# Gated delta rule: state increments on the whole TensorE array, and the inverse's corner blocks four pairs at a time

## The chip, the cores and the metric

One core of one Trainium2 chip runs one program. The metric is the device time in microseconds; the kernel before took 4512.85 us (median of three runs, 4510.68 to 4514.79). The change touches one stage of a two-layer network, the gated delta net, and one loop of that stage above all.

## What is computed

The stage is the reference's chunked gated delta rule: 4 batch rows x 512 tokens, 16 key heads of width 128, each with a group of 2 value heads, chunks of 64 tokens. Cut to what matters:

```
attn = -(k_beta k^T * decay), strictly lower;  attn = (I - attn)^-1 by rows     # 64 x 64 in each chunk
value_corrected = attn @ (v*beta);   k_cumdecay = attn @ (k*beta*g_exp)
for c in chunks:
    v_prime = value_corrected[c] - k_cumdecay[c] @ state
    out     = (q[c] @ state) * g_exp + intra[c] @ v_prime
    state   = state * g_exp_last + (k[c] * k_decay_all[c])^T @ v_prime          # the increment
```

`state` is 128 x 128 for each value head. The inverse of a 64 x 64 block is put together from two 32 x 32 inverses on its diagonal and a corner, which is the product of the upper left inverse, the lower left block of the matrix and the lower right inverse: two products of 32 x 32 blocks for each chunk and value head.

## The kernel before, in words

`delta_heads` goes through 64 visits: for each of 16 key heads (g) the 4 batch rows (b). A visit holds both value heads of the group (head 0 in partitions 0 to 63, head 1 in 64 to 127) and 8 chunks. Work is laid into 24 slots for each visit, three for each chunk: `rec(j, n)` is the recurrence of visit j, `back(j+1, n)` prepares the next visit, and `output(q, step)` finishes halves of visits. All engines walk through the same 24 slots, each with its own part, in program order, and wait for each other by semaphores. There is no scheduler: the order in the code is the order on the engine.

The recurrence of chunk c, named below by what it writes:

- slot 3c: TensorE multiplies keys with the state (L2227, for `UU`) and scaled queries with the state (L2230). VectorE makes `UU` (L2466).
- slot 3c+1: TensorE multiplies by the inverse `UBD` (L2240); ScalarE scales the result into `VP`, which is v_prime (L2338).
- slot 3c+2: TensorE makes the two heads' increments, keys `KD` times `VP` (L2245), and adds the intra-chunk part (L2250, `ITB`). VectorE updates the state `S` (L2474, or L2471 in chunk 0). The next chunk's L2227 waits for `S`.

So v_prime, increment, state and the next chunk form one chain through three engines, and TensorE's other work lies in the slots between: the value projections of the next visit (L2154), its gate projections (L2175), transposes (L2167, L2211, L2264) and the output projection (L2272).

What the change touches: `KD[i][hrows(h), c, :]` holds the keys scaled by a decay, made by ScalarE chunk by chunk in slots 5, 6, 11 and 12 (L2304). In slots 12 and 13 TensorE makes the first corner product, head 0 and then head 1, 8 chunks each (L2189, `CT` with `TT`, both 32 rows); ScalarE copies it to `ZS` in slot 14 (L2325); in slots 15 and 16 follows the second product (L2200), and in slot 17 ScalarE copies it into `UBD` (L2331). Head 1 uses the bank `BO`, which the output projection uses too. GpSimd scales queries (`QS`, L2410) and takes roots (`RM`, L2415). SyncE issues all loads of the next visit as soon as the visit before has ended. Every fourth visit (b = 2) ScalarE turns a tile of inverses, `TO`, in slot 18 (L2371).

fp32 matmuls run in two passes, so each counts as two MATMUL records.

Of the kernel before, what the change touches and what calls it, by code (L numbers as in the profile page):

```python
# [1557 lines left out]
NGE, BRN, KDEC, RINV, QEPS, GEL0, GEL1 = range(7)  # L1558
# [3 lines left out]
def delta_gates(nc, name, BA, W, C, GALL, GB, CW, grows, gerows):  # L1562
# [3 lines left out]
    with Stage(nc, name) as s:  # L1566
        def grid(n):
# [446 lines left out]
def delta_heads(nc, name, X, XT, GALL, CW, gerows, kq_d, it_d, l_d, uq_d, tq_d, W, C):  # L2014


    with Stage(nc, name) as s:
# [44 lines left out]
        lower = lambda h: slice(h * CHUNK + HB, (h + 1) * CHUNK)  # L2062

        @blk.sync
        def _(sp):
# [76 lines left out]
        def _(pe):  # L2142
            pe.wait_ge(filled, 5)

            def back(i, n):
# [12 lines left out]
                if n in (4, 8):  # L2158
# [131 lines left out]
        def _(act):  # L2290
            act.wait_ge(filled, 5)

            def back(i, n):
# [363 lines left out]
```

## Time and profile before

| | us |
|---|---|
| median of the runs | 4512.85 |
| the profiled execution, span | 4510.6 |
| around the span, of the median | 2.2 |
| `delta_heads`, from its first memset to its last `VP` | 1977.5 to 4011 |
| a visit with b = 0, 1 or 3 | 30.8 to 31.0 |
| a visit with b = 2 (with `TO`) | 33.8 |
| PE, DVE, ACT, POOL busy, share of the span | 90%, 59%, 50%, 15% |

Read the stage by the timeline of one visit: at 64 visits, 0.1 us in a visit is 6.4 us in the whole. A busy PE is not PE at its peak. A timeline row with `x4` runs from the start of its first instruction to the end of its last, and instructions overlap, so what a row costs the engine is the distance to the next row's start.

### The profile page before, as it was taken

Reading aid. Unit: us, or ns where it says so; the run is one execution under the profiler, and the core shown is the slowest. Engines: PE = TensorE matmul, PEld = TensorE weight load, DVE = VectorE, ACT = ScalarE, POOL = GpSimd, SP = SyncE. Lnnn points to the kernel's source line nnn. Section 1 sums busy time; section 2 is a strip of 40 time slices with the busy share of each in tenths; the row PEclk is TensorE's granted clock in tenths of the full one; section 3 lists DMA queues with packets and bytes.
Section 4 is the critical chain, followed back from the end, with each engine's and each line's share of the span. In section 5 each row is a group of like instructions: output and inputs, shape, how many; then the busy total and the mean of one; then the engine's idle time right before and its main releaser. Section 6 shows DMA issues by size and latency. Waiting matters only on the chain. (4 is left out here: it accounts for less than half of the span.)

```text
span 4510.6 us, 78839 instructions
## 1 busy us (share of the span) xinstructions
PE 4071.9 (90%) x27906; PEld 2727.9 (60%) x27906; DVE 2672.1 (59%) x7005; ACT 2269.5 (50%) x6185; POOL 658.7 (15%) x570
## 2 busy tenths in 40 slices
PE   7879988888896899979999999999999999978778
PEld 4555545555554566656666766666666666664444
DVE  4653467777634799856666665555666665532532
ACT  3541156666412566645555656555565655533122
POOL 0010000000000344421111111111111111111311
PEclk9879998989897999989999999999999999989879
DMA  2010100000100765553232332323232232212102
GB/s 74 1 32 1 46 1 2 2 2 2 32 1 15 203 230 204 209 166 88 65 85 68 78 87 71 87 72 86 68 83 70 75 87 72 74 53 86 37 24 87
DMA packets 402210, 318.95 MB, mean 71 GB/s; under 512 B 289248, under 2 KB 339104, under 8 KB 399776
## 3 DMA queue, kind: packets, MB, share of 16 engines
q1 hardware_dynamic: 398752, 305.53, 23.2%
q0 software_dynamic: 3072, 8.39, 0.6%
q8 instruction: 228, 3.74, 0.3%
q14 instruction: 158, 1.29, 0.1%
HBM read 195.94 MB, written 117.88 MB: 70 GB/s over the span
## 5 line engine op out<-in xcount | busy, mean ns | idle before, releaser
L2338 ACT ACTIVATE d_heads_VP<-d_heads_chain,d_GALL 128x128 f32<-128x128 f32 x512 | 187.6, 366 | 666.4 <-PE d_heads_chain L2240 664.8
L2474 DVE SCALAR_TENSOR_TENSOR d_heads_S<-d_heads_S,d_GALL,d_heads_chain 128x128 f32<-128x128 f32 x768 | 232.5, 344 | 436.2 <-PE d_heads_chain L2245 436.2
L598 ACT ACTIVATE b_heads_PR<-b_heads_sc,b_heads_NM 128x384 f32<-128x384 f32 (+3 forms) x512 | 272.5, 534 | 200.3 <-DVE b_heads_NM L666 200.3
L2415 POOL TENSOR_TENSOR d_heads_RM<-d_heads_MS,d_heads_mhalf 128x4 f32<-128x4 f32 x128 | 130.3, 1018 | 1204.3 <-DVE d_heads_MS L2487 1204.3
L1956 DVE SCALAR_TENSOR_TENSOR d_front_CY<-d_front_proj,d_CW,d_front_CY 128x511 f32<-128x511 f32 (+2 forms) x384 | 271.9, 745 | 46.3 <-ACT d_front_CY L1867 41.7
L2452 DVE SCALAR_TENSOR_TENSOR d_heads_CY<-d_heads_value,d_CW,d_heads_CY 128x511 f32<-128x511 f32 (+2 forms) x384 | 284.7, 742 | 22.3 <-ACT d_heads_CY L2298 20.4
L2154 PE MATMUL d_heads_value<-all_XT,d_heads_WVZ 128*128 128x512 f32 x512 | 271.2, 613 | 17.3 <-POOL d_heads_UBD L2396 17.3
L2272 PE MATMUL d_heads_projected<-d_heads_WO,d_heads_OT 128*128 128x256 f32 x1024 | 276.5, 394 | 0.7 <-ACT d_heads_OT L2357 0.7
L2466 DVE SCALAR_TENSOR_TENSOR d_heads_UU<-d_heads_chain,d_GALL,d_heads_VB 128x128 f32<-128x128 f32 x448 | 156.6, 350 | 193.5 <-PE d_heads_chain L2227 193.5
L2175 PE MATMUL d_heads_value<-d_heads_WVZ,all_XT 128*128 128x256 f32 x1024 | 269.9, 386 | 0.6 <-DVE d_heads_CY L2452 0.6
L2245 PE MATMUL d_heads_chain<-d_heads_VP,d_heads_KD 64*128 64x128 f32 x1792 | 220.4, 323 | 54.0 <-ACT d_heads_VP L2338 54.0
L546 PEld LDWEIGHTS b_heads_tp<-all_ident,b_heads_PR 128*128 128x128 f32 x1280 | 155.5, 154 | 169.7 <-ACT b_heads_PR L598 133.2
L2227 PE MATMUL d_heads_chain<-d_heads_S,d_heads_KQ 128*64 128x128 f32 x1792 | 249.5, 302 | 8.6 <-DVE d_heads_S L2474 2.6
L546 PE MATMUL b_heads_tp<-all_ident,b_heads_PR 128*128 128x128 f32 x1280 | 221.2, 308 | 38.3 <-DVE b_heads_PT L678 26.5
L1825 PE MATMUL d_front_proj<-all_XT,d_front_WKQ 128*128 128x512 f32 x512 | 236.7, 606 | 15.1 <-DMA d_front_WKQ<-w_d_qkvz 15.1
L2250 PE MATMUL d_heads_output<-d_heads_VP,d_heads_ITB 128*128 128x128 f32 x1024 | 244.2, 320 | 0.0
L2245 PEld LDWEIGHTS d_heads_chain<-d_heads_VP,d_heads_KD 64*128 64x128 f32 x1792 | 134.9, 184 | 176.8 <-ACT d_heads_VP L2338 163.5
L537 PE MATMUL b_heads_sc<-b_QKT,b_heads_QM 32*128 32x128 f32 (+3 forms) x1024 | 225.7, 519 | 13.1 <-DVE b_heads_QM L634 5.4
L2410 POOL TENSOR_TENSOR d_heads_QS<-d_heads_KQ,d_heads_GE 128x512 f32<-128x512 f32 x128 | 162.6, 1271 | 511.8 <-PE d_heads_output L2250 505.7
L2230 PE MATMUL d_heads_output<-d_heads_S,d_heads_QS 128*64 128x128 f32 x1792 | 227.0, 282 | 0.0
L2227 PEld LDWEIGHTS d_heads_chain<-d_heads_S,d_heads_KQ 128*64 128x64 f32 x1792 | 126.8, 137 | 158.7 <-DVE d_heads_S L2474 56.5
L2321 ACT ACTIVATE d_heads_SZ<-d_heads_value 64x256 f32<-64x256 f32 x512 | 193.4, 378 | 13.0 <-PE d_heads_value L2175 1.5
(347 smaller groups left out, 8918.1 us busy)
## 6 DMA issues: line engine op xcount, KB each, us to landing
d_kq<-d_front_KQ SPq DMA_DIRECT2D x64, 768.0 KB, 4.6
d_heads_KQ<-d_kq SPq DMA_DIRECT2D x64, 768.0 KB, 4.9
d_heads_GE<-d_gerows SPq DMA_DIRECT2D x128, 256.0 KB, 5.4
d_front_GR<-d_grows SPq DMA_DIRECT2D x32, 512.0 KB, 6.4
d_it<-d_front_LI SPq DMA_DIRECT2D x64, 256.0 KB, 2.1
d_l<-d_front_LI SPq DMA_DIRECT2D x64, 256.0 KB, 3.9
d_heads_ITB<-d_it SPq DMA_DIRECT2D x128, 128.0 KB, 2.7
d_heads_WVZ<-w_d_qkvz SPq DMA_DIRECT2D x32, 256.0 KB, 6.4
```

The costliest lines, as they stand in the source:

```text
L546: mm = nc.tensor.transpose(TP[j][:, k * P:(k + 1) * P], PR[p % 3][j][:, k * P:(k + 1) * P], C.ident[:, :])
L598: nc.scalar.activation(PR[p % 3][j][:, 0:width(p)], SC[p % 2][j][:, 0:width(p)], ACT.Exp, bias=NM[:, u % 2, t, slot:slot + 1], scale=-1.0 ...
L1825: mm = nc.tensor.matmul(FB[2 * (i % 2) + c][:, :], WKQ[:, k, g, col:col + HD], XT[:, k, b * SEQ:(b + 1) * SEQ], start=(k == 0), stop=(k == ...
L1956: stt(y, FB[2 * (i % 2) + c][:, 0:SEQ - j], CW[:, n, 3 - j:4 - j], y, ALU.mult, ALU.add).then_inc(convstep if j < 3 else convs, 1)
L2154: mm = nc.tensor.matmul(BV[h][:, :], w[:, k, h * HD:(h + 1) * HD], XT[:, k, b * SEQ:(b + 1) * SEQ], start=(k == 0), stop=(k == KT - 1))
L2175: mm = nc.tensor.matmul(BV[t // 2][:, (t % 2) * DM:(t % 2 + 1) * DM], XT[:, k, b * SEQ + t * P:b * SEQ + (t + 1) * P], w[:, k, 2 * HD:4 * HD],
L2227: mm = nc.tensor.matmul(R[0][hrows(h), 0:HD], kq[:, c, 0, :], S[:, h, :], start=True, stop=True)
L2245: mm = nc.tensor.matmul(R[h][:, HD:2 * HD], KD[i % 2][hrows(h), c, :], VP[c % 2][hrows(h), :], start=True, stop=True)
L2250: mm = nc.tensor.matmul(inter, ITB[i % 2][:, c, :], VP[c % 2][:, :], start=(c == 0), stop=True, skip_group_check=True)
L2272: mm = nc.tensor.matmul(BO[:, t * DM:(t + 1) * DM], OT[:, h, t * P:(t + 1) * P], WO[g % 2][:, h, :], start=(h == 0), stop=(h == 1))
L2452: stt(y, BV[h][:, 0:SEQ - j], CW[:, 2 * HK + 2 * g + h, 3 - j:4 - j], y, ALU.mult, ALU.add).then_inc(convstep if j < 3 else convs, 1)
L2474: stt(S[:, h, :], S[:, h, :], gate(i, GEL0 + h, c), R[h][:, HD:2 * HD], ALU.mult, ALU.add).then_inc(su, 1)
```

## The change

Keys for the increments are now kept twice, once for each head, over all 128 partitions, with the decay of the other head's rows set to zero (a table with zeros is made once in `delta_gates`). An increment is then a product over all 128 rows with the whole of `VP`. ScalarE copies the turned keys unscaled, four chunks at once, to `KR`; GpSimd multiplies them by the decays. For the corners, pairs of (head, even or odd chunk) sit as four 32 x 32 blocks on the diagonal of one 128 x 128 weight that is zero elsewhere (`CT`, then `ZS`), so that one matmul makes four blocks: 4 matmuls with 32 columns in slot 12, 4 with 64 columns in slot 15 (`UL`, a tile of its own), all in bank `BT`. Loads come in smaller pieces: 4 for each of `TT`, `UL` and `CT`, where there were 2 of `TT` and 2 of `CT`.

On TensorE, between the query product of chunk 4 and the key product of chunk 5 in a middle visit (`turned` is bank BT, `projected` is BO, `chain` the recurrence's banks), the kernel before has

```order
L2230 MATMUL d_heads_output<-d_heads_S,d_heads_QS 64x128 x2
L2189 MATMUL d_heads_turned<-d_heads_TT,d_heads_CT 32x32 x8
L2240 MATMUL d_heads_chain<-d_heads_UU,d_heads_UBD 128x128
L2189 MATMUL d_heads_projected<-d_heads_TT,d_heads_CT 32x32 x8
L2245 MATMUL d_heads_chain<-d_heads_VP,d_heads_KD 128x128 x2
L2250 MATMUL d_heads_output<-d_heads_VP,d_heads_ITB 128x128
L2175 MATMUL d_heads_value<-d_heads_WVZ,all_XT 128x256 x2
L2227 MATMUL d_heads_chain<-d_heads_S,d_heads_KQ 64x128 x2
```

and the changed kernel, with its own line numbers,

```order
L2242 MATMUL d_heads_output<-d_heads_S,d_heads_QS 64x128 x2
L2205 MATMUL d_heads_turned<-d_heads_TT,d_heads_CT 128x32 x4
L2253 MATMUL d_heads_chain<-d_heads_UU,d_heads_UBD 128x128
L2260 MATMUL d_heads_chain<-d_heads_VP,d_heads_KD 128x128 x2
L2265 MATMUL d_heads_output<-d_heads_VP,d_heads_ITB 128x128
L2196 MATMUL d_heads_value<-d_heads_WVZ,all_XT 128x256 x2
L2239 MATMUL d_heads_chain<-d_heads_S,d_heads_KQ 64x128 x2
```

Between `UU`'s product (L2240, L2253) and the increments (L2245, L2260) nothing is left; the first corner product stands ahead of `UU`'s product as a whole. In chunk 5 the second one (L2200, now L2212) moves in the same way, and there the gate projection is missing as well. On ScalarE, from `VP` of chunk 1 to what follows `VP` of chunk 3 in a middle visit, the kernel before has

```order
L2338 ACTIVATE d_heads_VP<-d_heads_chain,d_GALL 128x128
L2352 ACTIVATE d_heads_YN<-d_heads_YO,d_heads_RM 128x128 x2
L2304 ACTIVATE d_heads_KD<-d_heads_turned,d_GALL 128x128 x2
L2352 ACTIVATE d_heads_YN<-d_heads_YO,d_heads_RM 128x128 x2
L2304 ACTIVATE d_heads_KD<-d_heads_turned,d_GALL 128x128 x2
L2338 ACTIVATE d_heads_VP<-d_heads_chain,d_GALL 128x128
L2311 ACTIVATE d_heads_VV<-d_heads_CY 128x8x64
L2357 COPY d_heads_OT<-d_heads_projected 128x4x2x64
L2321 ACTIVATE d_heads_SZ<-d_heads_value 64x2x128 x4
L2338 ACTIVATE d_heads_VP<-d_heads_chain,d_GALL 128x128
L2311 ACTIVATE d_heads_VV<-d_heads_CY 128x8x64
L2304 ACTIVATE d_heads_KD<-d_heads_turned,d_GALL 128x128 x4
```

and the changed kernel

```order
L2351 ACTIVATE d_heads_VP<-d_heads_chain,d_GALL 128x128
L2365 ACTIVATE d_heads_YN<-d_heads_YO,d_heads_RM 128x128 x2
L2318 COPY d_heads_KR<-d_heads_turned 128x512
L2365 ACTIVATE d_heads_YN<-d_heads_YO,d_heads_RM 128x128 x2
L2351 ACTIVATE d_heads_VP<-d_heads_chain,d_GALL 128x128
L2324 ACTIVATE d_heads_VV<-d_heads_CY 128x8x64
L2370 COPY d_heads_OT<-d_heads_projected 128x4x2x64
L2334 ACTIVATE d_heads_SZ<-d_heads_value 64x2x128 x2
L2318 COPY d_heads_KR<-d_heads_turned 128x512
L2334 ACTIVATE d_heads_SZ<-d_heads_value 64x2x128 x2
L2351 ACTIVATE d_heads_VP<-d_heads_chain,d_GALL 128x128
L2324 ACTIVATE d_heads_VV<-d_heads_CY 128x8x64
```

Eight scaled copies to `KD` become two plain copies to `KR`, the second of them earlier, between the two halves of `SZ`. On GpSimd, whose order in a visit was `QS`, `RM`, `QS`, `RM`, four multiplications from `KR` to `KD` stand behind the second `QS` (slots 6 and 10).

The diff, cut to its core:

```diff
+            for h in range(GROUPS):
+                nc.gpsimd.memset(GALL[:, :, :, KDEC0 + h, :], 0.0).then_inc(cleared, 1)
...
-                nc.scalar.copy(place(GALL, KDEC, c2, h), of(kd, c2, h)).then_inc(placed, 1)
+                nc.scalar.copy(place(GALL, KDEC0 + h, c2, h), of(kd, c2, h)).then_inc(placed, 1)
...
-        KD, VB, SZ = (ring(n, [P, NCH, HD]) for n in ("KD", "VB", "SZ"))
+        VB, SZ = (ring(n, [P, NCH, HD]) for n in ("VB", "SZ"))
+        KR = ring("KR", [P, 4, HD])
+        KD = ring("KD", [P, NCH, GROUPS, HD])
         ITB, UBD = ring("ITB", [P, NCH, P]), ring("UBD", [P, NCH, P])
-        CT, TT = ring("CT", [P, NCH, HB]), ring("TT", [P, NCH, HB])
-        ZS = s.sb("ZS", [P, NCH, HB])
+        CT, TT = ring("CT", [P, NCH // 2, P]), ring("TT", [P, NCH // 2, HB])
+        UL = ring("UL", [P, NCH // 2, 2 * HB])
+        ZS = s.sb("ZS", [P, NCH // 2, P])
...
+        corner = [(h, par, slice((2 * h + par) * HB, (2 * h + par + 1) * HB)) for h in range(GROUPS) for par in range(2)]
...
+                for h, par, rows in corner:
+                    sp.dma_start(TT[i % 2][rows, :, :], half(tq_d[g], h, 0, par)).then_inc(ctl[i % 2], 16)
+                for h, par, rows in corner:
+                    sp.dma_start(UL[i % 2][rows, :, par * HB:(par + 1) * HB], half(uq_d[g], h, 1, par)).then_inc(ull[i % 2], 16)
...
-                if n in (12, 13):
-                    h = n - 12
-                    bank = (BT, BO)[h]
-                    if h == 0:
-                        pe.wait_ge(kds, 8 * i + 8)
-                        pe.wait_ge(ctl[i % 2], 64 * (i // 2 + 1))
-                    elif i >= 2:
-                        pe.wait_ge(added, 2 * (i - 1))
-                    for c in range(NCH):
-                        mm = nc.tensor.matmul(bank[lower(h), c * HB:(c + 1) * HB], CT[i % 2][upper(h), c, :],
-                                              TT[i % 2][upper(h), c, :], start=True, stop=True)
+                if n == 12:
+                    pe.wait_ge(krs, 2 * i + 2)
+                    pe.wait_ge(ctl[i % 2], 128 * (i // 2 + 1))
+                    for m in range(NCH // 2):
+                        mm = nc.tensor.matmul(BT[:, m * HB:(m + 1) * HB], CT[i % 2][:, m, :], TT[i % 2][:, m, :],
+                                              start=True, stop=True)
                     mm.then_inc(zl, 1)
-                if n in (15, 16):
-                    h = n - 15
-                    bank = (BT, BO)[h]
-                    if h == 0:
-                        pe.wait_ge(ubl[i % 2], 64 * (i // 2 + 1))
-                    pe.wait_ge(zc, 2 * i + h + 1)
-                    rows = lower(h)
-                    for c in range(NCH):
-                        mm = nc.tensor.matmul(bank[upper(h), 256 + c * HB:256 + (c + 1) * HB], ZS[rows, c, :],
-                                              UBD[i % 2][rows, c, rows.start:rows.stop], start=True, stop=True)
+                if n == 15:
+                    pe.wait_ge(ull[i % 2], 64 * (i // 2 + 1))
+                    pe.wait_ge(zc, 2 * i + 2)
+                    for m in range(NCH // 2):
+                        mm = nc.tensor.matmul(BT[:, 256 + 2 * m * HB:256 + 2 * (m + 1) * HB], ZS[:, m, :], UL[i % 2][:, m, :],
+                                              start=True, stop=True)
                     mm.then_inc(um, 1)
...
+                    if c == 0:
+                        pe.wait_ge(kds, 4 * (i + 1))
                     if c < NCH - 1:
                         for h in range(GROUPS):
-                            mm = nc.tensor.matmul(R[h][:, HD:2 * HD], KD[i % 2][hrows(h), c, :], VP[c % 2][hrows(h), :],
+                            mm = nc.tensor.matmul(R[h][:, HD:2 * HD], KD[i % 2][:, c, h, :], VP[c % 2][:, :],
...
-                    if q % 2 == 0 and q // 2 + 1 < VISITS:
-                        pe.wait_ge(uc, 2 * (q // 2 + 1) + 2)
...
-                if n in (5, 6, 11, 12):
-                    q = n // 10
+                if n in (5, 9):
+                    q = n // 9
                     act.wait_ge(ktr, 2 * i + q + 1)
-                    for c in range(4 * q + 2 * (n % 2 == q % 2), 4 * q + 2 * (n % 2 == q % 2) + 2):
-                        nc.scalar.activation(KD[i % 2][:, c, :], BT[:, (c % 4) * P:(c % 4 + 1) * P], ACT.Copy,
-                                             scale=gate(i, KDEC, c)).then_inc(kds, 1)
+                    if i > 0:
+                        act.wait_ge(kds, 4 * (i - 1) + 2 * q + 2)
+                    nc.scalar.copy(KR[q][:, :, :], BT[:, :].rearrange("p (c n) -> p c n", c=4)).then_inc(krs, 1)
...
+                    act.wait_ge(zl, i + 1)
                     for h in range(GROUPS):
-                        act.wait_ge(zl, 2 * i + h + 1)
-                        nc.scalar.copy(ZS[lower(h), :, :], (BT, BO)[h][lower(h), 0:256].rearrange("p (c n) -> p c n", c=NCH)
-                                       ).then_inc(zc, 1)
+                        nc.scalar.copy(ZS[hrows(h), :, h * CHUNK:h * CHUNK + HB],
+                                       BT[hrows(h), 0:P].rearrange("p (m n) -> p m n", m=NCH // 2)).then_inc(zc, 1)
...
+                if n in (6, 10):
+                    q = n // 10
+                    pool.wait_ge(krs, 2 * i + q + 1)
+                    for h in range(GROUPS):
+                        decay = GALL[:, i // BATCH, i % BATCH, KDEC0 + h, 4 * q:4 * q + 4].unsqueeze(2).broadcast_to([P, 4, HD])
+                        nc.gpsimd.tensor_tensor(KD[i % 2][:, 4 * q:4 * q + 4, h, :], KR[q][:, :, :], decay, ALU.mult
+                                                ).then_inc(kds, 1)
```

## Rows read from the trace of the kernel before

**Rows 1.** Timeline of TensorE, chunk 0 of a visit (start us, us, engine, line, operation, count).

```profile
2664.46 0.38 PE L2240 MATMUL d_heads_chain<-d_heads_VB,d_heads_UBD 128*128 128x128 f32 x2
2664.68 1.02 PE L2154 MATMUL d_heads_value<-all_XT,d_heads_WVZ 128*128 128x512 f32 x2
2665.64 0.49 PE L2245 MATMUL d_heads_chain<-d_heads_VP,d_heads_KD 64*128 64x128 f32 x4
2666.06 0.49 PE L2250 MATMUL d_heads_output<-d_heads_VP,d_heads_ITB 128*128 128x128 f32 x2
2666.38 1.02 PE L2154 MATMUL d_heads_value<-all_XT,d_heads_WVZ 128*128 128x512 f32 x2
```

**Rows 2.** Timeline of TensorE, chunks 4 to 7 of the same visit.

```profile
2680.94 0.69 PE L2189 MATMUL d_heads_turned<-d_heads_TT,d_heads_CT 32*32 32x32 f32 x16
2681.56 0.49 PE L2240 MATMUL d_heads_chain<-d_heads_UU,d_heads_UBD 128*128 128x128 f32 x2
...
2684.30 0.44 PE L2227 MATMUL d_heads_chain<-d_heads_S,d_heads_KQ 128*64 128x128 f32 x4
...
2685.51 0.49 PE L2240 MATMUL d_heads_chain<-d_heads_UU,d_heads_UBD 128*128 128x128 f32 x2
...
2686.54 0.49 PE L2245 MATMUL d_heads_chain<-d_heads_VP,d_heads_KD 64*128 64x128 f32 x4
...
2687.48 0.58 PE L2227 MATMUL d_heads_chain<-d_heads_S,d_heads_KQ 128*64 128x128 f32 x3
...
2690.06 0.49 PE L2245 MATMUL d_heads_chain<-d_heads_VP,d_heads_KD 64*128 64x128 f32 x4
...
2691.00 0.58 PE L2227 MATMUL d_heads_chain<-d_heads_S,d_heads_KQ 128*64 128x128 f32 x3
...
2694.51 1.02 PE L2154 MATMUL d_heads_value<-all_XT,d_heads_WVZ 128*128 128x512 f32 x2
```

**Rows 3.** Timeline of VectorE, state update after chunk 5.

```profile
2687.08 0.61 DVE L2474 SCALAR_TENSOR_TENSOR d_heads_S<-d_heads_S,d_GALL,d_heads_chain 128x128 f32<-128x128 f32 x2 [1.13 <-PE d_heads_chain L2245]
```

**Rows 4.** Timeline of TensorE, front stage: one column streamed for each 128 x 128 weight.

```profile
1806.73 1.95 PE L1836 MATMUL d_front_ssq<-d_front_ones,d_front_SQ 128*128 128x1 f32 x16
1808.53 1.96 PE L1825 MATMUL d_front_proj<-all_XT,d_front_WKQ 128*128 128x512 f32 x4
```

**Rows 5.** Timeline of ScalarE, same visit, chunks 5 and 6.

```profile
2686.03 0.37 ACT L2338 ACTIVATE d_heads_VP<-d_heads_chain,d_GALL 128x128 f32<-128x128 f32 x1 [0.40 <-PE d_heads_chain L2240]
...
2688.34 0.36 ACT L2331 COPY d_heads_UBD<-d_heads_projected 32x256 f32<-32x256 f32 x1
```

**Rows 6.** Timeline of ScalarE, the next visit (b = 2), v_prime of chunk 6.

```profile
2722.10 0.37 ACT L2338 ACTIVATE d_heads_VP<-d_heads_chain,d_GALL 128x128 f32<-128x128 f32 x1
```

**Rows 7.** Timeline of TensorE, that visit, chunk 6 and the next visit.

```profile
2722.52 0.49 PE L2245 MATMUL d_heads_chain<-d_heads_VP,d_heads_KD 64*128 64x128 f32 x4 [1.58 <-ACT d_heads_VP L2338]
...
2728.32 1.02 PE L2154 MATMUL d_heads_value<-all_XT,d_heads_WVZ 128*128 128x512 f32 x2
```

**Rows 8.** Granted clock and busy times behind that wait (stretch, length, engines, PEclk, DMA).

```profile
2723.30:2726.50 3.20, 3.20 (x17) 2.65 (x16) 1.30 (x4) 0.16 (x1) 0.00 (x0) 0.50 0.00 0
```

**Rows 9.** Timeline of ScalarE, four of the 15 copies to TO.

```profile
2341.00 1.94 ACT L2371 COPY d_heads_TO<-d_heads_INV 128x1024 f32<-128x1024 f32 x1
...
2467.68 1.93 ACT L2371 COPY d_heads_TO<-d_heads_INV 128x1024 f32<-128x1024 f32 x1
...
3730.44 1.93 ACT L2371 COPY d_heads_TO<-d_heads_INV 128x1024 f32<-128x1024 f32 x1
...
3856.74 1.94 ACT L2371 COPY d_heads_TO<-d_heads_INV 128x1024 f32<-128x1024 f32 x1
```

**Rows 10.** Timeline of GpSimd, second query scaling of the visit.

```profile
2669.37 1.27 POOL L2410 TENSOR_TENSOR d_heads_QS<-d_heads_KQ,d_heads_GE 128x512 f32<-128x512 f32 x1
```

**Rows 11.** Timeline of VectorE, the inverse step issued while it runs.

```profile
2669.85 1.05 DVE L1715 TENSOR_TENSOR d_heads_TMP<-d_heads_INV 128x234 f32<-128x234 f32 x1
```

**Rows 12.** Timeline of GpSimd, memsets at the start of the stage.

```profile
1977.55 1.84 POOL L2396 MEMSET d_heads_ITB<- 128x1024 f32 x2
```

More of the change, by code:

```diff
@@ L1557 @@
 SLOTS = 3 * NCH
-NGE, BRN, KDEC, RINV, QEPS, GEL0, GEL1 = range(7)
+NGE, BRN, KDEC0, KDEC1, RINV, QEPS, GEL0, GEL1 = range(8)
+KINDS = 8
 BETA, GSUM = range(2)
@@ L1575, in delta_gates @@
         bank, rbank, ebank = s.ps("bank"), s.ps("rows_bank"), s.ps("rows_exp_bank")
-        ld, steps, acts, made, st, lld, gd, turned, rows, placed = (s.sem(n) for n in (
-            "loaded", "dve_step", "act_step", "summed", "stored", "last_loaded", "g", "turned", "rows", "placed"))
+        ld, steps, acts, made, st, lld, gd, turned, rows, placed, cleared = (s.sem(n) for n in (
+            "loaded", "dve_step", "act_step", "summed", "stored", "last_loaded", "g", "turned", "rows", "placed", "cleared"))
         blk = s.block()
@@ L1590, in delta_gates, with _ @@
         pairs = [(c2, h) for c2 in range(2) for h in range(GROUPS)]
+        @blk.gpsimd
+        def _(pool):
+            for h in range(GROUPS):
+                nc.gpsimd.memset(GALL[:, :, :, KDEC0 + h, :], 0.0).then_inc(cleared, 1)
         @blk.sync
@@ L2047, in delta_heads @@
         kql = [s.sem(f"kq_loaded{r}") for r in range(3)]
-        gel, ubl, itl, ctl, wvz = ([s.sem(f"{n}{r}") for r in range(2)] for n in (
-            "ge_loaded", "u_loaded", "it_loaded", "c_loaded", "wvz_loaded"))
-        (const, filled, invl, diag, inv, turned, ust, wol, wos, proj, taps, convstep, convs, silus, ktr, kds, vtr, vbs, zmm,
+        gel, ubl, itl, ctl, ull, wvz = ([s.sem(f"{n}{r}") for r in range(2)] for n in (
+            "ge_loaded", "u_loaded", "it_loaded", "c_loaded", "u_lower_loaded", "wvz_loaded"))
+        (const, filled, invl, diag, inv, turned, ust, wol, wos, proj, taps, convstep, convs, silus, ktr, krs, kds, vtr, vbs, zmm,
          zs, zl, zc, um, uc, qs, kss, uu, vp, vpc, st, su, oi, yo, rowsq, ms, rms, yn, ot, otc, op, added) = (
@@ L2062, in delta_heads @@
         lower = lambda h: slice(h * CHUNK + HB, (h + 1) * CHUNK)
+        zeroed = (*ITB, *UBD, *CT, *UL, ZS)
+        FILLS = 1 + len(zeroed)
+        corner = [(h, par, slice((2 * h + par) * HB, (2 * h + par + 1) * HB)) for h in range(GROUPS) for par in range(2)]
         @blk.sync
@@ L2089, in block, with half @@
                                    [[HB, HB], [HB * HB, NCH], [1, HB]])
+                def half(x, h, k, par):
+                    return bass.AP(x.tensor, x.offset + (b * 32 + h * 16 + k * 8 + par) * HB * HB,
+                                   [[HB, HB], [2 * HB * HB, NCH // 2], [1, HB]])
+                for h, par, rows in corner:
+                    sp.dma_start(TT[i % 2][rows, :, :], half(tq_d[g], h, 0, par)).then_inc(ctl[i % 2], 16)
+                for h, par, rows in corner:
+                    sp.dma_start(UL[i % 2][rows, :, par * HB:(par + 1) * HB], half(uq_d[g], h, 1, par)).then_inc(ull[i % 2], 16)
                 for h in range(GROUPS):
-                    sp.dma_start(TT[i % 2][upper(h), :, :], block(tq_d[g], h, 0)).then_inc(ctl[i % 2], 16)
                     for k, rows in ((1, lower(h)), (0, upper(h))):
@@ L2096, in load_visit @@
                 x = l_d[i]
+                for h, par, rows in corner:
+                    src = bass.AP(x.tensor, x.offset + h * CHUNK * SEQ + par * CHUNK + HB,
+                                  [[SEQ, HB], [2 * CHUNK, NCH // 2], [1, HB]])
+                    sp.dma_start(CT[i % 2][rows, :, rows.start:rows.stop], src).then_inc(ctl[i % 2], 16)
                 for h in range(GROUPS):
-                    src = bass.AP(x.tensor, x.offset + h * CHUNK * SEQ + HB, [[SEQ, HB], [CHUNK, NCH], [1, HB]])
-                    sp.dma_start(CT[i % 2][upper(h), :, :], src).then_inc(ctl[i % 2], 16)
                     sp.dma_start(ITB[i % 2][hrows(h), :, h * CHUNK:(h + 1) * CHUNK],
@@ L2142, in _ @@
         def _(pe):
-            pe.wait_ge(filled, 5)
+            pe.wait_ge(filled, FILLS)
             def back(i, n):
@@ L2394, in _ @@
             nc.gpsimd.memset(mhalf[:, :], -0.5).then_inc(filled, 1)
-            for x in (*ITB, *UBD):
+            for x in zeroed:
                 nc.gpsimd.memset(x[:, :, :], 0.0).then_inc(filled, 1)
```

20 lines of the change are left out of this document (11 added, 9 removed).

## The prediction

> **What bounds the kernel now.** The 40 slices show one stage, the gated delta net, over nearly half of the span with TensorE at 9 tenths; the costliest groups are nearly all its own, and the chain that ended last covers too little to help. So I read the timeline of one visit, first TensorE, then the two engines that it waits for. The reader is to see two kinds of stretch. In chunk 0 [rows 1] TensorE never waits: each row starts where the one before leaves off, so what is taken out there comes off the visit. In chunks 5 and 6 [rows 2] it keeps pace with the chain: the key product at 2687.48 starts 0.40 after the state update at 2687.08 [rows 3], as soon as the first head's state is written. There only the chain counts.
>
> **Prices, from distances between starts.** A full 128 x 128 pass costs 0.11: the pair at 2664.46 is 0.22 before its successor [rows 1]. Two passes of 512 columns behind it last 0.96 before the increments, where the same form starts its successor 0.86 later in an undisturbed run of full passes (2 x 512/128 x 0.107); so 0.10 goes at the entry into the half-height increments. These take 0.42, and the full pair behind them 0.32 instead of 0.22: 0.10 at the exit [rows 1]. Increments and their borders: 0.10 + 0.42 + 0.10 = 0.62. Whole-array increments are four full passes, 0.43, with no border. Where TensorE is the bound, 0.2 (0.62 - 0.43) goes per chunk.
>
> Where it waits for v_prime the same edit costs. Half-height: 0.54 from the first increment (2686.54) to the state update (2687.08) [rows 2, 3]. Whole-array: one uncovered weight load (0.10, as at the exit above), then four passes of 0.107 one behind the other; the last starts at 0.43 and by a single pass's length (0.38 - 0.11 = 0.27, [rows 1]) ends at 0.70; with the same 0.05 of handover the update starts at 0.75. So +0.21 on the chain.
>
> The Trainium skill (TensorEngine Tiling, Theoretical Speedup) says that 64-row tiling brings up to 2x, which speaks against this change: by it the array work doubles from 0.21 to 0.43, and seven increments in 64 visits would cost 96 us. The row above has both borders in it, and with them the account turns to 0.2 in favour.
>
> **Corners.** Before: 16 records of 32 x 32 take 0.62 (2680.94 to 2681.56), four times per visit [rows 2]. After: 8 passes with 128-column weights, twice. How long such a pass takes with only 32 or 64 columns to stream, no row of this stage shows; the nearest is the front stage, one column on a 128 x 128 weight, 16 records in 1.80, 0.1125 each [rows 4]: the weight sets the pace. I take 0.11, eight in 0.90; from below 0.03 each, the 32 x 32 rate (0.52/16).
>
> The Trainium skill (TensorEngine Tiling, Instruction Overhead) puts a matmul of few columns at about 60 cycles; an estimate at the granted 2.4 GHz is 0.025 us each, 0.2 for eight. By it the corners alone would save 2.1 us per visit of TensorE time. Rows 4 show four times that price.
>
> **The visit after, chunk by chunk.**
>
> Chunks 0, 2, 3: other work covers v_prime. -0.2 each. Of chunk 0's, half is lost again in chunk 1, whose state update stands behind an inverse step of 1.05 on VectorE that ends (2670.90) 0.26 after GpSimd's query scaling does (2670.64, [rows 10, 11]); I read it as held up by GpSimd, and that ending moves only by half as much. Together -0.5.
>
> Chunk 4: counted from the first corner, the v_prime product started at 0.62; now its passes come behind nine weight times, at 1.0 and 1.1 instead of 0.73 and 0.84, so 0.27 later. `VP` started 0.52 after the product (2685.51 to 2686.03, [rows 2, 5]), so now at 1.41; it takes 0.37, and the increments follow 0.05 behind it (2722.10 + 0.37 to 2722.52, [rows 6, 7]): 1.83. Then 0.54 increments, 0.22, the gate projection 0.86 and a border of 0.10: next key product at 3.55; before 2684.30 - 2680.94 = 3.36. +0.19. TensorE stands idle some 0.6 between product and increments, since head 1's corner no longer lies there.
>
> Chunk 5: no projection behind it, so the chain decides: corner at 0.59, increments at 0.59 + 1.83, state +0.75, key product +0.40: 3.57, before 3.18 [rows 2]. +0.39.
>
> Chunk 6: the turned values now wait for both copies to `UBD`, which end 2.67 after `VP` of chunk 5 began (2686.03 to 2688.70, [rows 5]). That `VP` begins at 0.59 + 1.41 = 2.0 in chunk 5, so the copies end 1.10 into chunk 6, transposes start at 1.15; +0.49 for them, +0.42 to `VP`, +0.42 to the increments, +0.75, +0.40: 3.63, before 3.52. +0.11. Chunk 7 has no increment.
>
> Sum: -0.5 + 0.69 = +0.2 per visit, 13 us over 64.
>
> **What costs nothing.** ScalarE gets lighter, but none of the removed copies stands just ahead of a late `VP`, so nothing is gained by it. GpSimd, at 15% of the span, gets four products of 1.27 at most [rows 10], 5.1 us in a visit of 31; `KD` is ready half a visit ahead. They can hold up inverse steps on VectorE as in rows 11, up to 0.65 each; state updates of chunks 2 and 3 have some 0.6 of slack there, and with none the price would be 0.65 on one chunk in 40 visits, 26 us. Loads: eight more issues at 0.6 at most delay the rest by 5 us; corners are needed 17 us after, keys a visit after. Prologue: memsets of 1280 more columns plus `ZS`, at 0.92 for 1024 [rows 12], +1.6. Last visit, without covering work: seven chains, +1.4.
>
> **The clock takes part.** Every fourth visit `VP` waits for the copy to `TO`; TensorE stands for 1.58 [rows 7], and behind it the granted clock falls to 0.50, 1.2 GHz [rows 8]. From the increments of chunk 6 to the next visit it takes 5.80 there [rows 7] instead of 4.45 [rows 2]: 1.35 lost, 15 times. The copies to `TO` come 126.68 apart early and 126.30 late [rows 9]; the spacing settles, though the groups of four visits are alike from the start. I read this as a lock: the loss depends on where the low stretch falls on the work, and it settles where group plus loss keeps step with the clock's own rhythm. Then a group longer by 0.8 slides until the loss is 0.8 smaller, and the spacing stays. It can absorb 1.35 at most, 0.34 per visit.
>
> **Forecast: no change, 4518.** 4512.85 (2.25 over the profiled span, as the profiled execution has around it) + 1.6 + 1.4 + 2 for sliding into the new lock. Own range 4506 to 4528.
>
> **Rivals.**
>
> *Slower, 0.34.* The uncovered v_prime in chunks 4 to 6 decides, and the lock doesn't absorb it: +13 with the loss unchanged; with VectorE held up as priced, +39. Time 4529 to 4555, 4537 as a middle. For: idle TensorE beside a chain that is longer by 0.21 in every waiting chunk. Against: rows 9. It decides from +0.34 per visit on, or from +0.15 if there is no lock.
>
> *Faster, borders alone, 0.14.* The chain has slack that I count as full, in chunks 4 to 6, through earlier copies on ScalarE: -0.5 x 64 = -32, 4484. For: ScalarE works in chunks 4 to 6 almost without a gap, and is relieved. Against: 2687.08 to 2687.48.
>
> *Faster, cheap corners, 0.05.* At 0.03 per pass the product of v_prime comes 0.64 (8 x 0.08) earlier than in the forecast, in chunks 4 and 5 each: +0.2 - 1.3 = -1.1 per visit, 70 us, 4443. For: the 32 x 32 records [rows 2]. Against: rows 4.
>
> *A lower clock, 0.05.* The idle stretches of chunks 5 and 6, together some 1.4 us, bring in every visit what 1.58 brings in one of four [rows 7, 8]: 48 x 1.35 = +65, 4580. Against: they lie apart, with work in between.
>
> **Numbers.** Within 0.2% (9 us, about what a measurement of this kernel can tell from no change): the forecast, 0.42. Faster by more: the two rivals and a tail, 0.20. Slower by more: 0.38. The range leaves out the cheap corners and half of the other faster case below, the clock case and the end of the slower one above: 4476 to 4550.
>
> **What would show it.** Increments at about 0.43 from start to successor in chunks 0, 2 and 3, with 0.22 behind them. Corner passes at 0.11. ScalarE's `VP` as TensorE's releaser in chunks 4 and 5, with idle near 0.6. State updates 0.75 behind the first increment where it waits. `TO` spacing still 126.3. Wrong if `TO` spacing falls under 125.7 or rises over 126.9, if corner passes are well under 0.1, or if granted clock falls more often than once in four visits.

## The result, and the profile after

The changed kernel takes 4543.7 us (median of 4, 4540.0 to 4547.5), the kernel before 4513.8 beside it: ratio 1.0056, 95% interval 1.0037 to 1.0075. It is slower by some 25 us by the ratio, 30 by the medians: inside the range, and the rival "slower" came true, not the forecast. The profiled execution has a span of 4538.2, 27.6 more.

Visits with the same b agree to 0.02 us in all but a handful of cases, so chunks can be compared across kernels. The table gives the distance from one v_prime product to the next, the median over the ordinary visits (b = 0, 1, 3), in us; so the first corner product, which stands ahead of chunk 4's v_prime product, counts in row 3, and the second in row 4. The last row is the mean of whole visits without the first one; it is a little over the sum of a column where chunk 1 is longer with b = 1 (before: 4.57, elsewhere 4.44). Columns from "increments" on are experiments.

| chunk | before | after | increments | corners | split | all, SZ later |
|---|---|---|---|---|---|---|
| 0 | 4.43 | 4.25 | 4.25 | 4.43 | 4.25 | 4.25 |
| 1 | 4.44 | 4.66 | 4.66 | 4.45 | 4.65 | 4.45 |
| 2 | 4.01 | 3.95 | 3.95 | 4.01 | 3.94 | 3.94 |
| 3 | 4.09 | 4.22 | 3.92 | 4.39 | 3.68 | 3.68 |
| 4 | 3.95 | 4.18 | 3.97 | 4.16 | 3.57 | 3.57 |
| 5 | 3.41 | 3.75 | 3.52 | 3.75 | 3.80 | 3.31 |
| 6 | 3.41 | 3.33 | 3.33 | 3.12 | 3.33 | 3.12 |
| 7 | 3.03 | 3.03 | 3.03 | 3.03 | 3.03 | 3.03 |
| visit, mean | 30.83 | 31.38 | 30.64 | 31.39 | 30.28 | 29.44 |

TensorE of the changed kernel, timeline of chunk 0 (against [rows 1]):

```profile
2672.39 0.38 PE L2253 MATMUL d_heads_chain<-d_heads_VB,d_heads_UBD 128*128 128x128 f32 x2
2672.61 1.02 PE L2175 MATMUL d_heads_value<-all_XT,d_heads_WVZ 128*128 128x512 f32 x2
2673.47 0.61 PE L2260 MATMUL d_heads_chain<-d_heads_VP,d_heads_KD 128*128 128x128 f32 x4
2673.92 0.39 PE L2265 MATMUL d_heads_output<-d_heads_VP,d_heads_ITB 128*128 128x128 f32 x2
2674.14 1.02 PE L2175 MATMUL d_heads_value<-all_XT,d_heads_WVZ 128*128 128x512 f32 x2
```

The increments start 0.86 behind the projection instead of 0.96, take 0.45, and the pair behind them 0.22: both borders are gone, 0.18 for the chunk (4.43 to 4.25).

The same view, chunks 4 to 6 (against [rows 2]):

```profile
2688.55 1.08 PE L2205 MATMUL d_heads_turned<-d_heads_TT,d_heads_CT 128*128 128x32 f32 x8
2689.46 0.47 PE L2253 MATMUL d_heads_chain<-d_heads_UU,d_heads_UBD 128*128 128x128 f32 x2
2690.39 0.71 PE L2260 MATMUL d_heads_chain<-d_heads_VP,d_heads_KD 128*128 128x128 f32 x4 [0.46 <-ACT d_heads_VP L2351]
...
2692.12 0.44 PE L2239 MATMUL d_heads_chain<-d_heads_S,d_heads_KQ 128*64 128x128 f32 x4
...
2692.70 1.10 PE L2212 MATMUL d_heads_turned<-d_heads_UL,d_heads_ZS 128*128 128x64 f32 x8
2693.64 0.44 PE L2253 MATMUL d_heads_chain<-d_heads_UU,d_heads_UBD 128*128 128x128 f32 x2
2694.54 0.71 PE L2260 MATMUL d_heads_chain<-d_heads_VP,d_heads_KD 128*128 128x128 f32 x4 [0.46 <-ACT d_heads_VP L2351]
...
2695.70 0.58 PE L2239 MATMUL d_heads_chain<-d_heads_S,d_heads_KQ 128*64 128x128 f32 x3 [0.22 <-DVE d_heads_S L2494]
...
2696.93 0.63 PE L2223 MATMUL d_heads_turned<-all_ident,d_heads_VV 128*128 128x128 f32 x4 [0.33 <-ACT d_heads_UBD L2344]
2697.39 0.39 PE L2253 MATMUL d_heads_chain<-d_heads_UU,d_heads_UBD 128*128 128x128 f32 x2
...
2699.39 0.58 PE L2239 MATMUL d_heads_chain<-d_heads_S,d_heads_KQ 128*64 128x128 f32 x3 [0.22 <-DVE d_heads_S L2494]
```

Eight corner passes hold the product back by 0.91 and 0.94 (0.11 to 0.12 each), and behind it TensorE now waits 0.46 for `VP`, twice. The state update of chunk 5, VectorE:

```profile
2695.29 0.61 DVE L2494 SCALAR_TENSOR_TENSOR d_heads_S<-d_heads_S,d_GALL,d_heads_chain 128x128 f32<-128x128 f32 x2 [1.52 <-PE d_heads_chain L2260]
```

It starts 0.75 behind the first increment (2694.54), where before it was 0.54 [rows 2, 3].

In the third visit of each four, `VP` of chunk 6 still waits for the copy to `TO`. TensorE, two of these visits:

```profile
2731.16 0.71 PE L2260 MATMUL d_heads_chain<-d_heads_VP,d_heads_KD 128*128 128x128 f32 x4 [1.58 <-ACT d_heads_VP L2351]
...
2859.81 0.71 PE L2260 MATMUL d_heads_chain<-d_heads_VP,d_heads_KD 128*128 128x128 f32 x4 [1.58 <-ACT d_heads_VP L2351]
```

Busy times behind each wait (stretch, length, PE, PEld, DVE, ACT, POOL, granted clock, DMA share, GB/s):

```profile
2733.00:2736.40 3.40, 3.40 (x15) 2.77 (x12) 1.04 (x2) 0.37 (x1) 0.00 (x0) 0.50 0.00 0
2861.10:2864.50 3.40, 3.40 (x25) 2.96 (x25) 1.80 (x4) 0.37 (x1) 0.55 (x1) 1.00 0.00 0
```

The wait is the same 1.58 as in [rows 7], but the clock fell to 0.50 (1.2 GHz) behind only 5 of the 15, where before it fell behind all. Such a group of four visits takes 128.65, one without the fall 127.04; before, 126.29.

So the 27.6 are: +21.6 from the first v_prime product of the first visit to that of the last (0.57 on average in each of 48 visits, less 0.39 in each of the 15 third visits that wait for the copy), +1.3 in the last visit (22.2 to 23.5), and +4.7 outside. Outside, 2.7 come ahead of the stage, in code that the change touches only by two memsets and by where copies go, and show in the granted clock. Busy times near the start of the front stage, before, then after:

```profile
1490.00:1500.00 10.00, 9.54 (x48) 7.63 (x49) 6.91 (x10) 5.48 (x9) 0.00 (x0) 0.83 0.78 259
```

```profile
1490.00:1500.00 10.00, 10.00 (x37) 7.91 (x38) 5.41 (x8) 3.69 (x6) 0.00 (x0) 0.53 0.78 250
```

Granted 0.53 instead of 0.83. Over all profiles of this study the first memset of the stage scatters from 1977.5 to 1989.5, and the time behind the last v_prime product from 497.4 to 503.8 (500.4 before, 503.4 after), so I count neither as the change's.

### The profile page after: what moved, and what is told of

Its sections match the earlier page's. It is cut to its first block and busy times, and to the rows that moved or that the text cites. A ratio compares the mean times of both kernels' runs of the same rounds, so it can differ in the third digit from the quotient of the medians.

```text
span 4538.2 us, 73275 instructions
## 1 busy us (share of the span) xinstructions
PE 3994.9 (88%) x24834; PEld 2768.7 (61%) x24834; DVE 2714.9 (60%) x7005; ACT 2192.9 (48%) x5801; POOL 935.2 (21%) x833
## 5 line engine op out<-in xcount | busy, mean ns | idle before, releaser
L2260 PE MATMUL d_heads_chain<-d_heads_VP,d_heads_KD 128*128 128x128 f32 x1792 | 299.1, 289 | 113.0 <-ACT d_heads_VP L2351 112.0
L2260 PEld LDWEIGHTS d_heads_chain<-d_heads_VP,d_heads_KD 128*128 128x128 f32 x1792 | 249.0, 190 | 205.6 <-ACT d_heads_VP L2351 195.3
L2430 POOL TENSOR_TENSOR d_heads_KD<-d_heads_KR,d_GALL 128x512 f32<-128x512 f32 x256 | 273.7, 1089 | 245.0 <-ACT d_heads_KR L2318 245.0
L1722 DVE TENSOR_TENSOR d_heads_TMP<-d_heads_INV 128x30 f32<-128x30 f32 (+14 forms) x450 | 231.1, 513 | 2.6
```

Source lines behind the costliest of these rows:

```text
L2260: mm = nc.tensor.matmul(R[h][:, HD:2 * HD], KD[i % 2][:, c, h, :], VP[c % 2][:, :], start=True, stop=True)
L2430: nc.gpsimd.tensor_tensor(KD[i % 2][:, 4 * q:4 * q + 4, h, :], KR[q][:, :, :], decay, ALU.mult).then_inc(kds, 1)
```

## The experiments

Two questions: which part costs what, and what the clock has to do with it.

**Increments alone.** The kernel before with `KR`, the padded `KD` and the whole-array increments.

```diff
- R[h][:, HD:2 * HD], KD[i % 2][hrows(h), c, :], VP[c % 2][hrows(h), :]
+ R[h][:, HD:2 * HD], KD[i % 2][:, c, h, :], VP[c % 2][:, :]
```

> The kernel before with the whole-array increments alone (padded keys per head, made by GpSimd), the corners as they were. Chain theory: chunks 0 and 3 gain 0.18 us, chunk 2 only some 0.06 because the state update stands just behind, and chunks 1, 5 and 6, where the increments wait for v_prime, lose 0.21 each; chunk 4 is even. Ordinary visits go from 30.8 to 30.9-31.1 us, the kernel to 4505-4525 us, less if the clock falls more seldom than before. GpSimd theory (its four products hold VectorE up): the loss follows the products, ordinary visits 31.3, 4540. Corner theory (the corners cost it all): 30.3-30.6 in a visit, 4485-4500.

4504.5 us, ratio 0.9972 (0.9962 to 0.9982): this half of the change is faster by itself, by 0.3%. Chunks 0 to 3 came as the chain theory has them, but the visit takes 30.64, under its 30.9 to 31.1: chunk 5 loses 0.11 instead of 0.21, and chunk 6 gains 0.08. By the visit the corner theory, 30.3 to 30.6, comes nearer; by the time the chain theory does, 4505 at its lower end.

**Corners alone.** The changed kernel with half-height increments.

```diff
- KD[i % 2][:, c, h, :], VP[c % 2][:, :],
+ KD[i % 2][hrows(h), c, h, :], VP[c % 2][hrows(h), :],
```

> The changed kernel with half-height increments, read from the same padded keys: only the shape of the increments is undone, GpSimd's products and the new corners stay. Chain theory: 0.18 us is lost again in chunks 0 and 3, 0.06 in chunk 2, and 0.21 comes back in chunks 1, 5 and 6: ordinary visits 31.1-31.2 instead of 31.37, 4515-4535 us. GpSimd theory: visits stay at 31.3-31.4. Corner theory: visits at 31.5 or more, since only the increments' gain is given up, 4550.

4543.6, 1.0060 (1.0046 to 1.0073); visits 31.39, missed by the chain and the corner theory, 0.2 and 0.1 off. The corners cost 0.56 per visit beside half-height increments (30.83 to 31.39) and 0.74 beside whole-array ones (30.64 to 31.38): the 0.19 that the increments gain is lost once the new corners stand beside them. TensorE in chunk 5 shows where:

```profile
2699.07 0.49 PE L2260 MATMUL d_heads_chain<-d_heads_VP,d_heads_KD 64*128 64x128 f32 x4 [0.46 <-ACT d_heads_VP L2351]
...
2700.02 0.58 PE L2239 MATMUL d_heads_chain<-d_heads_S,d_heads_KQ 128*64 128x128 f32 x3
...
2701.47 0.63 PE L2223 MATMUL d_heads_turned<-all_ident,d_heads_VV 128*128 128x128 f32 x4 [0.54 <-ACT d_heads_UBD L2344]
```

The key product comes 0.21 earlier than with whole-array increments, and the turned values wait 0.54 for the copies to `UBD` instead of 0.33: chunk 5 takes 3.75 either way. The GpSimd theory's figure fits this kernel, but it had 31.3 for increments alone as well, which has the same products and takes 30.64: it falls.

**Copy to `TO` later, in both kernels.**

```diff
- if n == 18 and b == 2 and g + 1 < HK:
+ if n == 19 and b == 2 and g + 1 < HK:
```

> The changed kernel with the copy to TO put behind VP of chunk 6 instead of ahead of it. Stall theory: the third visit of four becomes an ordinary one (31.4 instead of 32.9 or 34.5 us), granted clock no longer falls in the stage, TO copies 125.5 us apart; 15 x 2.1 = 32 us off, 4512. Lock theory (the clock keeps its own rhythm): low stretches come somewhere else, spacing stays near 127, 4535-4545.

> The kernel before with the same move of the copy to TO. Stall theory: four visits take 123.2-123.4 us instead of 126.3, 15 x 3.0 = 45 us off, 4469; then the change alone costs what its ordinary visits say, 64 x 0.55 = 35 us, as the distance to the run of the changed kernel with the same move. Lock theory: low stretches come somewhere else, spacing stays near 126.3, 4505-4515.

After: 4511.6, 0.9983 (0.9973 to 0.9994); before: 4475.5, 0.9901 (0.9886 to 0.9916). Every visit is an ordinary one, groups take 125.48 and 123.28, and the granted clock falls nowhere in the visits. Without the wait there is no fall: the clock does not fall by a rhythm of its own that could take a longer group in. The two stand 36 us apart, as 64 x 0.55 = 35 has it: the change without the clock.

**Half-height where `VP` is waited for.** The changed kernel, increments of chunks 1, 5 and 6 half-height.

```diff
- KD[i % 2][:, c, h, :], VP[c % 2][:, :],
+ KD[i % 2][hrows(h) if c in (1, 5, 6) else slice(0, P), c, h, :],
+ VP[c % 2][hrows(h) if c in (1, 5, 6) else slice(0, P), :],
```

> The changed kernel with half-height increments in chunks 1, 5 and 6 alone, where they wait for v_prime. Chain theory: 0.21 us comes back in chunk 1 and in chunk 6; in chunk 5 what comes back ahead of the key product is lost again behind it, since the turned values wait for ScalarE's copies to UBD: ordinary visits 30.9-31.0 instead of 31.38, 4513-4525 us. Corner theory (the shape of the increments is even, the corners are all): 31.3-31.4.

Visits of 31.02 (chunk 1 4.45, chunk 5 3.75, chunk 6 3.12): as the chain theory has it, the gain of chunk 5 hidden. The time, 4533.3 (1.0025, 1.0010 to 1.0041), missed the expectation; the clock fell behind 13 of the 15 waits, which is the likely reason. The run is also the forecast's own case, a visit longer by 0.2 than before (31.02 against 30.83). A lock would have kept its groups of four visits at 126.3; they took 125.65 to 128.49, 127.25 in the mean, and the kernel is slower than before.

**Corners split.** One matmul of four ahead of the product, three behind it (the same in slots 15 and 16).

```diff
- if n == 12:
+ if n in (12, 13):
...
-     for m in range(NCH // 2):
+     for m in (range(0, 1) if n == 12 else range(1, NCH // 2)):
```

> The changed kernel with each corner product cut in two: one of its four matmuls ahead of the v_prime product, where all four stood, three behind it, where TensorE waits for ScalarE's VP. Corner theory: the corners' cost is their 0.9 us ahead of the product; 0.5 goes in chunk 3 to 4 and 0.5 in chunk 4 to 5, and the increments are not later than 0.95 behind the product: ordinary visits 30.2-30.6, 4470-4500 us. Rival (ScalarE's copies behind the corners set the pace, by um and zl): the copies slide with the later corners and chunk 5 loses what chunks 3 and 4 gain, 30.9-31.4, 4515-4545.

4466.0, 0.9880 (0.9865 to 0.9894), visits 30.28. TensorE, chunk 4:

```profile
2673.76 0.41 PE L2206 MATMUL d_heads_turned<-d_heads_TT,d_heads_CT 128*128 128x32 f32 x2
2674.14 0.49 PE L2257 MATMUL d_heads_chain<-d_heads_UU,d_heads_UBD 128*128 128x128 f32 x2
2674.47 0.75 PE L2206 MATMUL d_heads_turned<-d_heads_TT,d_heads_CT 128*128 128x32 f32 x6
2675.09 0.71 PE L2264 MATMUL d_heads_chain<-d_heads_VP,d_heads_KD 128*128 128x128 f32 x4
```

The same eight passes, and the increments start 0.95 behind the product, 0.02 later than in the changed kernel, which has nothing in between (2689.46 to 2690.39). It was the place of the corners, not their work.

**Copies to `UBD` earlier.** The changed kernel, ScalarE's two copies in slot 16 ahead of `SZ`, not in slot 17.

```diff
- if n == 17:
+ if n == 16:
      act.wait_ge(um, i + 1)
```

> The changed kernel with ScalarE's two copies to UBD taken ahead of the two SZ and the two YN activations that stand in front of them; nothing else moves. Theory that ScalarE's order bounds chunk 5 (the turned values wait for the copies): the product of chunk 6 comes 0.4-0.5 earlier, of which 0.1-0.3 may be lost again as YN runs into VP of chunk 6; ordinary visits 31.0-31.2, 4518-4532 us. Rival (TensorE's own work bounds chunk 5): unchanged within 0.05 per visit, 31.35-31.4, 4540-4547.

Visits 31.01, chunk 5 3.38 instead of 3.75, 4521.9 (0.9999, 0.9988 to 1.0009). ScalarE, chunks 5 and 6:

```profile
2694.90 0.37 ACT L2351 ACTIVATE d_heads_VP<-d_heads_chain,d_GALL 128x128 f32<-128x128 f32 x1 [0.81 <-PE d_heads_chain L2253]
2695.17 0.73 ACT L2329 COPY d_heads_UBD<-d_heads_turned 32x256 f32<-32x256 f32 x2
2695.93 0.78 ACT L2340 ACTIVATE d_heads_SZ<-d_heads_value 64x256 f32<-64x256 f32 x2
2696.73 1.28 ACT L2365 ACTIVATE d_heads_YN<-d_heads_YO,d_heads_RM 128x128 f32<-128x128 f32 x4
2698.23 0.37 ACT L2351 ACTIVATE d_heads_VP<-d_heads_chain,d_GALL 128x128 f32<-128x128 f32 x1 [0.22 <-PE d_heads_chain L2253]
```

The order of ScalarE's queue set chunk 5.

**All four moves, on the new corners, the old ones, and the old form.** The first has the four edits above. The second has the mixed increments and the two moves of copies on increments alone, the third the two moves on the kernel before.

> The changed kernel with four moves together: corner products cut one matmul ahead of the v_prime product and three behind it, half-height increments in chunks 1, 5 and 6, the copies to UBD ahead of SZ and YN, the copy to TO behind VP of chunk 6. Theory that each chunk's cost adds up by what bounds it: 31.38 - 1.08 (corners) - 0.42 (chunks 1 and 6) - 0.37 (copies) - 0.2 (chunk 5, no longer hidden by the copies) = 29.3 per visit, every visit alike but for 0.2, no fall of the granted clock; 4365-4395 us. Rival (with the corners gone ScalarE becomes the bound in chunks 4 to 6, VP waits behind YN and SZ): the gains of copies and half-height chunks are lost again, 29.8-30.2, 4405-4440.

> The same three moves without the new corners: the old 32 x 32 corners with head 0 ahead of the v_prime product and head 1 behind it, whole-array increments in chunks 0, 2, 3 and 4, half-height ones in 1, 5 and 6, copies to UBD and to TO moved. By addition 30.64 - 0.2 (chunk 1) - 0.1 to 0.5 (chunks 5 and 6) = 30.0-30.3 per visit, 4420-4445 us. Against the run with all, its distance tells what four pairs per matmul are worth once they are placed behind the product: 0.7-1.0 per visit, 45-65 us. Rival: none of it, within 10 us of that run.

> The kernel before with the copies to UBD and the copy to TO moved, nothing of the change in it: the old form under the same care. 30.5-30.7 per visit, 4450-4475 us; its distance to the run before is what whole-array increments are worth where TensorE is the bound (chunks 0, 2 and 3: 0.18 + 0.06 + 0.18 = 0.42 per visit, 27 us). Rival (whole-array increments gain nothing even there): the two within 10 us.

4416.9 (0.9785, 0.9768 to 0.9802), 4427.4 (0.9809, 0.9795 to 0.9824) and 4460.4 (0.9872, 0.9855 to 0.9889); visits 29.92, 30.19 and 30.56. The last two stand 33 us apart by the medians and 22 from the first v_prime product to the last in the profiles, on both sides of the 27 expected: whole-array increments pay where TensorE is the bound. The first missed its sum by 0.6 and went its rival's way. ScalarE, then TensorE there:

```profile
2663.94 1.28 ACT L2370 ACTIVATE d_heads_YN<-d_heads_YO,d_heads_RM 128x128 f32<-128x128 f32 x4
2665.24 0.37 ACT L2356 ACTIVATE d_heads_VP<-d_heads_chain,d_GALL 128x128 f32<-128x128 f32 x1
```

```profile
2664.52 0.39 PE L2257 MATMUL d_heads_chain<-d_heads_UU,d_heads_UBD 128*128 128x128 f32 x2
2665.27 0.66 PE L2282 MATMUL d_heads_projected<-all_ident,d_heads_YN 128*128 128x128 f32 x4 [0.36 <-ACT d_heads_YN L2370]
2665.86 0.49 PE L2264 MATMUL d_heads_chain<-d_heads_VP,d_heads_KD 64*128 64x128 f32 x4
```

`VP` of chunk 6 follows `YN` without a gap, 0.72 behind its product (2664.52), and TensorE waits 0.36 for `YN` itself, whose transposes stand ahead of the increments. So the first two stand only 11 us apart, not 45 to 65.

**`SZ` later.**

```diff
- if n in (8, 9, 15, 16):
+ if n in (8, 9, 15, 20):
```

> The kernel with all four moves, and the last two SZ activations of ScalarE moved from ahead of YN to behind VP of chunk 6. Theory that ScalarE's queue is what ends the gain in chunk 6 (VP starts 0.72 behind the product instead of 0.42): VP comes at 0.42 again, ordinary visits go from 29.84 to 29.5-29.6, 4392-4405 us. Rival (something else holds VP, or the later SZ holds the next visit's projections): within 0.05 per visit of 29.84 or above it, 4412-4430.

4403.0, 0.9731 (0.9712 to 0.9751): faster than both kernels, by 2.7% against before. ScalarE, then TensorE, chunk 6:

```profile
2657.70 1.28 ACT L2369 ACTIVATE d_heads_YN<-d_heads_YO,d_heads_RM 128x128 f32<-128x128 f32 x4
2659.53 0.37 ACT L2355 ACTIVATE d_heads_VP<-d_heads_chain,d_GALL 128x128 f32<-128x128 f32 x1 [0.54 <-PE d_heads_chain L2257]
```

```profile
2659.10 0.39 PE L2257 MATMUL d_heads_chain<-d_heads_UU,d_heads_UBD 128*128 128x128 f32 x2
```

`VP` waits for TensorE again, 0.43 behind the product, and ordinary visits take 29.36 where that run had 29.84 (medians). The third visits lose, 30.34 for 29.95: the copy to `TO` and the later `SZ` now both stand ahead of the copy `OT`, for which TensorE waits 0.61 in chunk 7. Against the run with the old corners, whose `VP` starts at 0.42 already, the gain is 24 us by the medians (the kernel before beside them had 4521.0 and 4514.8) and 34 from the first v_prime product to the last; the move itself was not run there.

## Why the prediction came out as it did

**Right: the prices.** Borders 0.10 each, the state update at 0.75, corner passes at 0.11. From the first corner to the next key product: 3.57 measured (2688.55 to 2692.12), 3.55 forecast; chunk 5 3.58 (2692.12 to 2695.70), 3.57 forecast; chunk 6 3.69, forecast 3.63. The three give +0.78 against the forecast's +0.69; TensorE's wait in chunks 4 and 5 was 0.46 for "some 0.6". The last visit cost 1.3 for 1.4; of the 1.6 for memsets nothing shows (24.0 from the stage's first memset to its first v_prime product, 25.1 before). The Trainium skill (TensorEngine Tiling, Instruction Overhead) gives each matmul an overhead of about 60 cycles, the same for few columns as for 60; the trace differs, 0.11 for a pass of 32 columns and 0.12 for one of 64.

**Mis-sized: "-0.5" for chunks 0 to 3.** Measured -0.18 + 0.22 - 0.06 - 0.18 = -0.2 (chunk 3 up to the first corner, as in increments alone). Two readings failed.

Chunk 1 was read from one visit (b = 1), where an inverse step of 1.05 [rows 11] covers most of the slower increments; with b = 1 the chunk did lose only 0.09 (4.57 to 4.66). In the other three visits the step ends earlier. VectorE of the kernel before, the visit ahead of it (b = 0):

```profile
2638.89 1.01 DVE L1715 TENSOR_TENSOR d_heads_TMP<-d_heads_INV 128x30 f32<-128x30 f32 x1
2639.90 0.60 DVE L2474 SCALAR_TENSOR_TENSOR d_heads_S<-d_heads_S,d_GALL,d_heads_chain 128x128 f32<-128x128 f32 x2
```

and TensorE there:

```profile
2639.36 0.49 PE L2245 MATMUL d_heads_chain<-d_heads_VP,d_heads_KD 64*128 64x128 f32 x4 [0.44 <-ACT d_heads_VP L2338]
...
2640.30 0.58 PE L2227 MATMUL d_heads_chain<-d_heads_S,d_heads_KQ 128*64 128x128 f32 x3
```

The update starts 0.54 behind the increments, the price of a bare chain, and TensorE had waited 0.44 for `VP`: chunk 1 is a waiting chunk like 5 and 6. The changed kernel has 1.15 from increments to key product (2646.54 to 2647.69) for 0.94 here, the whole 0.21:

```profile
2646.54 0.71 PE L2260 MATMUL d_heads_chain<-d_heads_VP,d_heads_KD 128*128 128x128 f32 x4 [0.44 <-ACT d_heads_VP L2351]
...
2647.69 0.58 PE L2239 MATMUL d_heads_chain<-d_heads_S,d_heads_KQ 128*64 128x128 f32 x3 [0.22 <-DVE d_heads_S L2494]
```

In chunk 2 "state updates of chunks 2 and 3 have some 0.6 of slack" failed. TensorE and VectorE of the kernel before, chunk 2:

```profile
2673.46 0.39 PE L2240 MATMUL d_heads_chain<-d_heads_UU,d_heads_UBD 128*128 128x128 f32 x2
...
2675.18 0.61 DVE L2474 SCALAR_TENSOR_TENSOR d_heads_S<-d_heads_S,d_GALL,d_heads_chain 128x128 f32<-128x128 f32 x2 [0.59 <-PE d_heads_chain L2245]
...
2675.91 0.44 PE L2227 MATMUL d_heads_chain<-d_heads_S,d_heads_KQ 128*64 128x128 f32 x4
...
2676.50 1.13 PE L2272 MATMUL d_heads_projected<-d_heads_WO,d_heads_OT 128*128 128x256 f32 x4
```

The second head's update ends 2.33 behind the product, the key product starts at 2.46: the slack is 0.13. The changed kernel:

```profile
2683.04 0.61 DVE L2494 SCALAR_TENSOR_TENSOR d_heads_S<-d_heads_S,d_GALL,d_heads_chain 128x128 f32<-128x128 f32 x2 [0.56 <-PE d_heads_chain L2260]
...
2683.59 0.54 PE L2239 MATMUL d_heads_chain<-d_heads_S,d_heads_KQ 128*64 128x128 f32 x4
...
2684.28 1.13 PE L2285 MATMUL d_heads_projected<-d_heads_WO,d_heads_OT 128*128 128x256 f32 x4
```

The key product, at 2683.59 now, meets the end of the update (2683.65): key and query products together take 0.69 (2683.59 to 2684.28) for 0.59 before, and of 0.18 only 0.06 is left.

**Failed: "the spacing stays".** The forecast of no change rested on a lock that takes a longer group in. `TO` spacing went to 127.04 and 128.65, over the 126.9 named as proof against it. That alone does not refute the lock, which was to take in 0.34 per visit and met 0.55. Two experiments do: with the copy moved there was neither wait nor fall, and with half-height increments where `VP` is waited for, at +0.2 per visit, the groups scattered and the kernel was slower. Only the kernel before fits the reading: its 15 falls start 126.29 or 126.30 apart throughout, while its early groups take 126.21 to 126.68. Why it holds there and not elsewhere stays open. What is true of it is that the same wait need not cost a fall: 10 of 15 falls went away, unplanned, and gave 10 x 1.6 = 16 us back (1.6 between groups of 128.65 and 127.04).

Without the lock the prediction's own rival had 4529 to 4555 with 4537 in the middle, on +0.2 per visit. That the time came so near that middle is luck: the visits cost +0.55, 35 us instead of 13, and the falls that went away made up for most of the difference.

**Right: GpSimd costs nothing,** though it does hold VectorE: in corners alone, with b = 0, the `UU` that follows chunk 1 starts 3.34 behind the product, in the kernel before 3.08, and the next product comes at 4.45 and 4.44 all the same: TensorE is the bound there.

**Half-height or whole.** The Trainium skill (TensorEngine Tiling, Theoretical Speedup) promises up to 2x for 64-row tiles. In chunk 0 the trace shows the opposite, 0.18 lost to the borders; where `VP` is waited for, 0.21 gained. Both hold, chunk by chunk.

## What to carry to other kernels

Ask of every stretch which wait ends last, in each kind of iteration and not in one of them, and give each its own form: whole-array passes where the engine is the bound, the form with the shortest latency where the chain is. Work that nobody waits for soon belongs behind the instruction that the chain waits for; moving most of it there was worth 1.1 us per visit here, and only after that did its new form pay. A part's cost is not the sum of its pieces while another queue (here ScalarE's, by the copies to `UBD`) ends the same stretch.

## What the hardware showed

Behind the same wait of 1.57 to 1.60 us, once in each four visits, the granted clock fell to 0.50 for 3.4 us in all of 15 cases (before), 11 (increments), 8 (corners), 5 (after), 13 (mixed, four of them for 6.8), 4 (split) and 6 (copies earlier). What decides it stays open: the wait is the same, with the fall and without it.
